# A fourth table for the scatter sums, and one-hot rows for chunks of six node blocks, in a graph network layer

## The chip, the core and the metric

The kernel runs on one core of one Trainium2 chip. The metric is the device time of one launch in microseconds (us). The engines have short names in what follows: PE is TensorE, DVE is VectorE, ACT is ScalarE, POOL is GpSimd and SP is SyncE; PEld is the loading of weights into PE. "Busy" is the time in which an engine executes an instruction that the profile counts.

## What is computed

A layer of a graph network over 12500 nodes with 64 features and 400000 edges, which come sorted by dst:

```python
h = maximum(layernorm(x), 0)
row, col = src, dst
edge_in = concatenate([h[col], edge_attr], axis=1)
flow_out = segment_sum(mlp2(edge_in, Wo1, bo1, Wo2, bo2) * (row < col), row)
flow_in = segment_sum(mlp2(edge_in, Wi1, bi1, Wi2, bi2) * (row > col), row)
out = x + mlp2(concatenate([flow_in, flow_out], axis=1), Wn1, bn1, Wn2, bn2)
```

`mlp2` is two dense layers (128 hidden, 64 out), each with bias and relu. An edge counts in one direction only, so it adds one row of 64 numbers to the sum of its node `row`, in a half of its own for each direction.

## The kernel before

**Stages.** The program has four blocks, one after another. `prepare` normalizes the nodes, projects them, stores the projections, builds key rows of the edges, and clears the tables of sums in device memory. `edge_phase` runs the two-layer network over the edges and adds up the results. `repair_phase` is skipped unless a flag says that an assumption on the edges' order failed. `node_phase` adds the tables and runs the last network, 14 steps of 7 x 128 nodes.

**Groups and two ways to add.** The edges go through in 782 groups of 512 (four tiles of 128). One step of the edge loop (a position `i` of the planner's order, class `Plan`) starts one group on every engine. DVE masks the edges (line 1096), PE transposes (1239), multiplies by the first weights (1263, 1266) and by the second (1253), ACT moves between PSUM and SBUF (1298, 1313, 1328). Then the results are added in one of two ways.

- 574 *scattered* groups: for each of the four tiles DVE makes a matrix of equal keys (`same`, 1134), PE adds rows of the same node (1275), ACT copies them out (`flow_sb`, 1335), DVE writes the target rows (`slot_u`, 1178), and POOL issues an indirect DMA that adds 128 rows of 256 bytes to a table in device memory (1387). Scatter number n goes to table n mod 3, and POOL waits in front of it until the last scatter on that table has landed (1386). `flow_sb` and `slot_u` are rings of `FLOWS` = 7 groups; DVE and ACT wait in them for the scatters of the group seven before (1177, 1334).
- 208 *sorted* groups, in 7 batches: their results are put in order by key with one-hot products (1226, 1345) and stored in a stash. Later the stash is read back in tiles, and each tile is multiplied into the sums of the node blocks that its keys can meet. This is the work of the *units*.

**Units, chunks, pairs, takes.** A chunk is a run of `CHUNK` = 4 node blocks of 128 nodes. A unit is one tile against one chunk. For it DVE writes a row of one-hots as wide as the chunk (`hot`, a ring of `HOT` = 16, line 1088: 512 columns of 16 bits where a chunk is full), and PE makes one matmul for each node block that the tile can meet (1206, 193 columns out of a 128 x 128 block of `hot`). Two neighbouring blocks form a pair, and a pair has one of three PSUM slots (`ps_s`, pair q in slot q mod 3). When all tiles have been through, DVE *takes* the pair: it waits for PE, reduces it, adds a count to `found` and adds it to `sums` (1053 to 1066). The matmul that opens pair q + 3 waits for the take of pair q (1204).

**Order.** Each engine runs its own list in order. In one step DVE does, among others, mask, `same`, `onehot`, `slot_u` and then the units' hots of this position, with the takes between them. PE does the first half of a position's units at the end of its step and the second half in the next step. Where a take stands on DVE is set in `lay_out`: `BEHIND` = 10 units behind the pair's last one, but before the first unit of pair q + 3.

**Clearing.** Each table is cleared in 15 pieces (14 of 448 KB and one of 32 KB) with at most three in flight: the first `EARLY` = 21 at the start on SP's queue, then one behind each of the 14 projection stores, the rest behind them and in front of the key store (519), and the last `LATE` = 9 on POOL's queue at the start of the edge phase. POOL's first scatter waits for all of them.

**Node phase.** In each step SP loads the step's part of all three tables (1790, a ring of 4 steps), DVE adds them (`pairs` 1821, `flow` 1826), adds the sorted sums (1830, 1832) and, three steps later, the result to `x` (1838). PE transposes and multiplies (1855, 1863, 1871, 1876).

Of the kernel before, what the change touches and what calls it, by code (L numbers as in the profile page):

```python
# [25 lines left out]
LATE = 9  # L26
CLEARING = 3
TABLES = 3
# [16 lines left out]
CHUNK = 4  # L45
TAIL = 2e-6
BEHIND = 10
FIN = 6
HOT = 16
# [40 lines left out]
class Plan:  # L90
# [70 lines left out]
    def lay_out(self, sh, ends):  # L161
# [3 lines left out]
        for batch in range(BATCHES):  # L165
# [13 lines left out]
            for h0, h1, kind in sorted(starts):  # L179
# [11 lines left out]
                for b in tiles:  # L191
                    blocks = [h for h in range(h0, h1) if low[b] < (h + 1) * P and high[b] > h * P]
                    mine.append({"chunk": chunk, "tile": b, "lot": FIRST_LOT[batch] + b // LOT, "width": (h1 - h0) * P,
                                 "blocks": [(h - h0, pairs[(h - h0) // 2], (h - h0) % 2) for h in blocks]})
# [14 lines left out]
        for q, pair in enumerate(self.pairs):  # L209
            after = min(pair["last"] + BEHIND, len(self.units) - 1)  # L210
            if q + 3 < len(self.pairs):
                after = min(after, self.pairs[q + 3]["first"] - 1)
# [19 lines left out]
def gnn_kernel(nc, x, src, dst, ea, Wo1, bo1, Wo2, bo2, Wi1, bi1, Wi2, bi2, Wn1, bn1, Wn2, bn2, out):  # L232
# [18 lines left out]
    with ExitStack() as ctx:  # L251
# [29 lines left out]
        with ExitStack() as edges:  # L281
            keep["cols"] = edges.enter_context(nc.sbuf_tensor("cols", [P, sh.groups, FIELDS], I16))
            keep["count"] = edges.enter_context(nc.sbuf_tensor("count", [P, GROUP], U16))
# [67 lines left out]
def prepare(nc, sh, keep, x, src, dst, Wo1, bo1, Wo2, bo2, Wi1, bi1, Wi2, bi2, Wn1, bn1, Wn2, bn2,  # L351
# [15 lines left out]
    with ExitStack() as ctx:  # L367
# [109 lines left out]
        def _(sp):  # L477
# [17 lines left out]
            for s in range(steps):  # L495
# [4 lines left out]
                clear_tables(sp, keep["zeros"], pieces, tables_zeroed, EARLY + s, EARLY + s + 1)  # L500
# [16 lines left out]
            clear_tables(sp, keep["zeros"], pieces, tables_zeroed, EARLY + steps, len(pieces))  # L517
# [11 lines left out]
        def _(pool):  # L529
# [6 lines left out]
            pool.iota(count[:], pattern=[[1, GROUP]], base=0, channel_multiplier=0,  # L536
# [118 lines left out]
        def _(dve):  # L655
# [102 lines left out]
            for b in range(SB):  # L758
                nc.vector.scalar_tensor_tensor(order_r[:, b, :].rearrange("q (t p) -> q p t", t=TILES),
                                               src_r[:, b, :].rearrange("q (p t) -> q p t", t=TILES), float(GROUP),  # L760
                                               count[:].rearrange("q (t p) -> q p t", t=TILES),
# [118 lines left out]
def edge_phase(nc, sh, plan, keep, ea, proj, row_keys, order_keys, stash, tables, late_pieces,  # L880
# [6 lines left out]
    with ExitStack() as ctx:  # L887
# [155 lines left out]
        def _(dve):  # L1043
# [24 lines left out]
            def multiply_in(u):  # L1068
# [19 lines left out]
                nc.vector.tensor_scalar(hot[:, u % HOT, 0:unit["width"]], keep["count"][:, 0:unit["width"]],  # L1088
# [630 lines left out]
def node_phase(nc, sh, keep, x_sb, x_again, sums, sums_back, sorted_out, out_parts, tables, out):  # L1719
# [11 lines left out]
    with ExitStack() as ctx:  # L1731
# [10 lines left out]
        pairs = sb("pairs", [P, 2, LOT])  # L1742
        flow = sb("flow", [P, 2, STEP, 2 * FEAT])
# [12 lines left out]
        tables_added = sem("tables_added")  # L1756
        inward_added = sem("inward_added")
# [25 lines left out]
        def _(sp):  # L1783
            def load(turn, k):
                s, r = turn * 4 + k, k % RING
                if not isinstance(s, int) or s >= RING:
                    sp.wait_ge(front_made, s - RING + 1)
                    sp.wait_ge(tables_added, s - RING + 1)
# [20 lines left out]
        def _(dve):  # L1809
# [4 lines left out]
            def step(turn, k):  # L1814
                s, r, r4 = turn * 4 + k, k % 2, k % RING
                static = isinstance(s, int)
                if not static or s < steps:
                    dve.wait_ge(parts_in[r4], (turn + 1) * (16 * TABLES))  # L1818
                    if not static or s >= 2:
                        dve.wait_ge(flow_added, s - 1)  # L1820
                    nc.vector.tensor_tensor(pairs[:, r, :], parts[:, r4, 0, :], parts[:, r4, 1, :],  # L1821
                                            ALU.add).then_inc(front_made, 1)
                    dve.wait_ge(front_made, s + 1)
                    if not static or s >= 2:
                        dve.wait_ge(flow_tr, s - 1)
                    nc.vector.tensor_tensor(flow[:, r, :, :].rearrange("p t n -> p (t n)"), pairs[:, r, :],  # L1826
                                            parts[:, r4, 2, :], ALU.add).then_inc(tables_added, 1)
                    nodes = bass.ds(s * STEP, STEP)
                    dve.wait_ge(tables_added, s + 1)
                    nc.vector.tensor_tensor(flow[:, r, :, 0:FEAT], flow[:, r, :, 0:FEAT], sums[:, nodes, :],  # L1830
                                            ALU.add).then_inc(inward_added, 1)
# [93 lines left out]
```

## Time and profile before

| | us |
|---|---|
| median of 3 runs | 4802.49 |
| lowest and highest run | 4794.92, 4816.24 |
| the profiled execution's own time | 4802.31 |
| its span, first to last instruction | 4800.5 |

| busy in the span | PE | PEld | DVE | ACT | POOL |
|---|---|---|---|---|---|
| us | 4240.8 | 3560.2 | 4050.8 | 3008.6 | 3799.6 |
| share | 88% | 74% | 84% | 63% | 79% |

The span falls into stretches that the tables below use: preparation until 169 us, the first scatter at 192 us, the first units at 656 us, and the node phase's loads from 4714 us. From 4409 to 4630.5 us the last and densest batch of units runs (positions 758 to 777). Idle time in front of an instruction is put down to what ended it; "issue" is idle time that no wait of the profile explains. A busy share is an average over stretches with different limits, so a row is to be read with the stretch that it is from. PE's time is that of pipelined instructions: matmuls in a row end closer together than one of them lasts.

### The profile page before, as it was taken

Reading aid. Unit: us, or ns where it says so; the run is one execution under the profiler, and the core shown is the slowest. Engines: PE = TensorE matmul, PEld = TensorE weight load, DVE = VectorE, ACT = ScalarE, POOL = GpSimd, SP = SyncE. Lnnn points to the kernel's source line nnn. Section 1 sums busy time; section 2 is a strip of 40 time slices with the busy share of each in tenths; the row PEclk is TensorE's granted clock in tenths of the full one; section 3 lists DMA queues with packets and bytes.
Section 4 is the critical chain, followed back from the end, with each engine's and each line's share of the span. In section 5 each row is a group of like instructions: output and inputs, shape, how many; then the busy total and the mean of one; then the engine's idle time right before and its main releaser. Section 6 shows DMA issues by size and latency. Waiting matters only on the chain. (4 is left out here: it accounts for less than half of the span.)

```text
span 4800.5 us, 121104 instructions
## 1 busy us (share of the span) xinstructions
PE 4240.8 (88%) x35383; PEld 3560.2 (74%) x35383; DVE 4050.8 (84%) x16118; ACT 3008.6 (63%) x6309; POOL 3799.6 (79%) x2349
## 2 busy tenths in 40 slices
PE   5688789999999999999999999999999999999865
PEld 4466567787777777777777778887778778888753
DVE  7666578888888888988888988899888899999964
ACT  4588766666666666666666666666666665554222
POOL 5588888888888888888888888888888888888751
PEclk9899999999999999999999999999999999999987
DMA  7877676666766666766667666667666666666456
GB/s 271 224 139 135 119 134 122 116 122 113 131 115 120 118 119 115 131 121 120 116 115 129 120 117 122 114 119 131 118 120 119 116 125 110 107 111 105 63 121 199
DMA packets 951619, 609.82 MB, mean 127 GB/s; under 512 B 706960, under 2 KB 834197, under 8 KB 948636
## 3 DMA queue, kind: packets, MB, share of 16 engines
q1 hardware_dynamic: 492312, 475.77, 34.8%
q0 software_dynamic: 331296, 79.09, 28.0%
q10 hardware_dynamic: 127370, 47.16, 4.0%
q8 instruction: 312, 5.11, 0.4%
q14 instruction: 329, 2.70, 0.2%
HBM read 435.57 MB, written 166.11 MB: 125 GB/s over the span
## 5 line engine op out<-in xcount | busy, mean ns | idle before, releaser
L1387 POOL DMA_INDIRECT flow<-flow_sb,slot_u x2296 | 3707.5, 1615 | 808.7 <-issue 629.9
L1206 PE MATMUL ps_s<-tile_sb,hot 128*128 128x193 bf16 x14988 | 1528.1, 249 | 273.4 <-DVE hot L1088 250.6
L1206 PEld LDWEIGHTS ps_s<-tile_sb,hot 128*128 128x128 bf16 x14988 | 1276.7, 99 | 463.9 <-DVE hot L1088 419.9
L1088 DVE TENSOR_SCALAR hot<-count,offset 128x512 bf16<-128x512 uint16 (+2 forms) x4479 | 1419.3, 377 | 6.8 <-DVE offset L1082 0.2
L1253 PE MATMUL ps_z<-w_second,hidden 128*128 128x128 f32 x6256 | 854.9, 281 | 57.3 <-ACT hidden L1328 56.8
L1253 PEld LDWEIGHTS ps_z<-w_second,hidden 128*128 128x128 f32 x6256 | 779.3, 196 | 78.4 <-ACT hidden L1328 77.9
L1263 PE MATMUL ps_h<-maskedT,w_edge 128*128 128x512 f32 x1564 | 826.2, 610 | 0.0
L1298 ACT ACTIVATE maskedT<-ps_t 128x512 f32<-128x512 f32 x782 | 460.6, 589 | 537.3 <-PE ps_t L1239 527.8
L1275 PEld LDWEIGHTS ps_f<-both,same 128*128 128x128 f32 x4592 | 605.7, 192 | 209.3 <-issue 189.3
L1328 ACT ACTIVATE hidden<-ps_h 128x512 f32<-128x512 f32 x782 | 461.4, 590 | 380.1 <-PE ps_h L1266 376.8
L1134 DVE SCALAR_TENSOR_TENSOR same<-keys_sb,col,tri 128x128 f32<-128x128 uint16 x2296 | 669.2, 343 | 0.0
L1360 ACT ACTIVATE signs<-order_sb,order_col 128x512 bf16<-128x512 f32 x832 | 591.6, 714 | 100.7 <-ACT in_order L1345 100.7
L1275 PE MATMUL ps_f<-both,same 128*128 128x64 f32 x4592 | 576.4, 268 | 0.6 <-ACT flow_sb L1335 0.6
L1096 DVE TENSOR_TENSOR masked<-edges_sb,cols 128x512 f32<-128x512 f32 x782 | 530.9, 679 | 9.8 <-DMA edges_sb<-in_edge_attr 9.7
L1313 ACT ACTIVATE both<-ps_z 128x512 f32<-128x512 f32 x782 | 462.9, 592 | 83.6 <-PE ps_z L1253 82.0
L1239 PE MATMUL ps_t<-ident,masked 128*128 128x128 f32 x3128 | 481.6, 277 | 34.3 <-DVE masked L1096 34.3
L1317 ACT ACTIVATE ps_z<-b_second 128x512 f32<-128x512 f32 x781 | 469.9, 602 | 25.4
L1119 DVE COPY_PREDICATED both<-cols,both 128x256 f32<-128x256 int16 x782 | 343.4, 439 | 138.9 <-ACT both L1313 138.5
L1345 ACT ACTIVATE in_order<-ps_o 128x390 bf16<-128x390 f32 x416 | 206.9, 497 | 300.7 <-PE ps_o L1226 294.4
L1239 PEld LDWEIGHTS ps_t<-ident,masked 128*128 128x128 f32 x3128 | 355.0, 143 | 53.4 <-DVE masked L1096 40.8
L1178 DVE TENSOR_SCALAR slot_u<-kept,spare 128x4 uint32<-128x4 f32 x574 | 142.3, 248 | 295.0 <-DMA flow<-flow_sb,slot_u 254.4
L1226 PE MATMUL ps_o<-parts_of,place_of 128*128 128x195 bf16 x3328 | 354.0, 248 | 38.6 <-ACT in_order L1345 37.7
(133 smaller groups left out, 3679.9 us busy)
## 6 DMA issues: line engine op xcount, KB each, us to landing
keys_sb<-row_keys SPq DMA_DIRECT2D x574, 256.0 KB
edges_sb<-in_edge_attr SPq DMA_DIRECT2D x782, 128.0 KB
order_sb<-order_keys SPq DMA_DIRECT2D x208, 256.0 KB
stash<-in_order ACTq DMA_DIRECT2D x208, 196.0 KB
tile_sb<-stash SPq DMA_DIRECT2D x104, 392.0 KB
flow<-flow_sb,slot_u POOLq DMA_INDIRECT x2296
keys_sb<-row_keys SPq DMA_DIRECT2D x208, 128.0 KB
window<-proj SPq DMA_DIRECT2D x782, 31.5 KB
```

The costliest lines, as they stand in the source:

```text
L1088: nc.vector.tensor_scalar(hot[:, u % HOT, 0:unit["width"]], keep["count"][:, 0:unit["width"]], offset[:, c % 2, at:at + 1], None, ALU.is_e ...
L1096: nc.vector.tensor_tensor(masked[:, n % MASKEDS, :, :, :], edges_sb[:, n % 4, :, :].unsqueeze(2).to_broadcast([P, TILES, 2, FEAT]), cols[: ...
L1134: last = nc.vector.scalar_tensor_tensor(same[:, k % SAMES, t, :], keys_sb[:, r, 0, t * P:(t + 1) * P], col[:, k % 4, t:t + 1], tri[:], ALU ...
L1206: last = nc.tensor.matmul(ps_s[:, q % 3, side * SPAN:(side + 1) * SPAN], hot[:, u % HOT, b * P:(b + 1) * P], tile_sb[:, unit["lot"] % FIN, ...
L1239: last = nc.tensor.transpose(ps_t[:, t * P:(t + 1) * P], masked[:, a % MASKEDS, t, :, :].rearrange("p d f -> p (d f)"), ident[:])
L1253: last = nc.tensor.matmul(ps_z[:, t * P:(t + 1) * P], hidden[:, c % 2, t * P:(t + 1) * P], keep["w_second"][:], start=False, stop=(t == TI ...
L1263: nc.tensor.matmul(ps_h[:], keep["w_edge"][:], maskedT[:, b % 2, :], start=True, stop=False)
L1275: last = nc.tensor.matmul(ps_f[:, t * FEAT:(t + 1) * FEAT], same[:, k % SAMES, t, :], message(d)[:, t, :], start=True, stop=True)
L1313: act.activation(both[:, c % BOTHS, :, :, :].rearrange("p t d f -> p (t d f)"), ps_z[:], ACT.Relu).then_inc(both_made, 1)
L1317: act.activation(ps_z[:].rearrange("p (t n) -> p t n", t=TILES), keep["b_second"][:].unsqueeze(1).to_broadcast([P, TILES, 2 * FEAT]), ACT. ...
L1360: act.activation(signs[:, t % 2, :], order_sb[:, k % 2, :], ACT.Sign, bias=keep["order_col"][:, group, t:t + 1], accum_out=rank[:, k % 2, ...
L1387: pool.indirect_dma_start(out=tables[c], out_offset=bass.IndirectOffsetOnAxis(ap=slot_u[:, k % FLOWS, t:t + 1], axis=0), in_=flow_sb[:, k ...
```

## The change

There are four tables instead of three (`TABLES`). Tile t of a group now always goes to table t, and a scatter waits for the fourth scatter before it. The fourth table is cleared in preparation with the others, two pieces instead of one behind each projection store (`PER_STEP`). In the node phase a fourth part is loaded in each step and DVE has one more addition, `others`, of the third and the fourth part; several semaphores there are merged into `front_made` and `flow_added`.

A chunk has six node blocks instead of four. A unit's hot row is up to 768 columns wide, and DVE writes only the columns from the first block to the last that the tile can meet. The ring of hots has 11 places instead of 16. Takes stand up to 6 units behind the pair's last one instead of 10, and they may now stand behind the first unit of pair q + 3: up to `HOT` - 5 = 6 units behind it, within the same position.

```diff
+PER_STEP = 2
-TABLES = 3
+TABLES = 4
-CHUNK = 4
+CHUNK = 6
-BEHIND = 10
+BEHIND = 6
-HOT = 16
+HOT = 11
...
-                    mine.append({"chunk": chunk, "tile": b, "lot": FIRST_LOT[batch] + b // LOT, "width": (h1 - h0) * P,
+                    mine.append({"chunk": chunk, "tile": b, "lot": FIRST_LOT[batch] + b // LOT,
+                                 "from": blocks[0] - h0, "to": blocks[-1] + 1 - h0,
...
             if q + 3 < len(self.pairs):
-                after = min(after, self.pairs[q + 3]["first"] - 1)
+                first = self.pairs[q + 3]["first"]
+                after = min(after, first + HOT - 5, self.at_position[self.units[first]["position"]][-1])
...
-                clear_tables(sp, keep["zeros"], pieces, tables_zeroed, EARLY + s, EARLY + s + 1)
+                clear_tables(sp, keep["zeros"], pieces, tables_zeroed, min(EARLY + PER_STEP * s, len(pieces)),
+                             min(EARLY + PER_STEP * (s + 1), len(pieces)))
...
-            clear_tables(sp, keep["zeros"], pieces, tables_zeroed, EARLY + steps, len(pieces))
+            clear_tables(sp, keep["zeros"], pieces, tables_zeroed, EARLY + PER_STEP * steps, len(pieces))
...
-            pool.iota(count[:], pattern=[[1, GROUP]], base=0, channel_multiplier=0,
+            pool.iota(count[:], pattern=[[1, CHUNK * P]], base=0, channel_multiplier=0,
...
-                nc.vector.tensor_scalar(hot[:, u % HOT, 0:unit["width"]], keep["count"][:, 0:unit["width"]],
+                needed = slice(unit["from"] * P, unit["to"] * P)
+                nc.vector.tensor_scalar(hot[:, u % HOT, needed], keep["count"][:, needed],
                                         offset[:, c % 2, at:at + 1], None, ALU.is_equal).then_inc(hot_made, 1)
...
+        others = sb("others", [P, 2, LOT])
...
-                    sp.wait_ge(front_made, s - RING + 1)
-                    sp.wait_ge(tables_added, s - RING + 1)
+                    sp.wait_ge(front_made, (s - RING + 1) * 3)
...
                     nc.vector.tensor_tensor(pairs[:, r, :], parts[:, r4, 0, :], parts[:, r4, 1, :],
                                             ALU.add).then_inc(front_made, 1)
-                    dve.wait_ge(front_made, s + 1)
+                    nc.vector.tensor_tensor(others[:, r, :], parts[:, r4, 2, :], parts[:, r4, 3, :],
+                                            ALU.add).then_inc(front_made, 1)
+                    dve.wait_ge(front_made, (s + 1) * 3 - 1)
...
                     nc.vector.tensor_tensor(flow[:, r, :, :].rearrange("p t n -> p (t n)"), pairs[:, r, :],
-                                            parts[:, r4, 2, :], ALU.add).then_inc(tables_added, 1)
+                                            others[:, r, :], ALU.add).then_inc(front_made, 1)
...
-                    pe.wait_ge(inward_added, s + 1)
-                    pe.wait_ge(flow_added, s + 1)
+                    pe.wait_ge(flow_added, (s + 1) * 2)
```

## Rows read from the trace of the kernel before

**Rows 1.** The page's first part: busy time, share of the span, instructions

```profile
PE 4240.8 (88%) x35383; PEld 3560.2 (74%) x35383; DVE 4050.8 (84%) x16118; ACT 3008.6 (63%) x6309; POOL 3799.6 (79%) x2349
```

**Rows 2.** Stretches: length, engines' busy time (count), granted clock, DMA share, GB/s

```profile
192.00:656.00 464.00, 372.14 (x2498) 283.50 (x2496) 282.73 (x1243) 373.24 (x846) 386.71 (x239) 0.97 0.74 135
656.00:3800.00 3144.00, 2928.17 (x25090) 2478.60 (x25091) 2777.02 (x11398) 2098.99 (x4483) 2618.43 (x1619) 0.99 0.68 120
3800.00:4409.00 609.00, 580.11 (x5193) 504.56 (x5190) 578.85 (x2372) 352.59 (x725) 506.39 (x316) 0.99 0.65 111
4409.00:4630.50 221.50, 184.40 (x1674) 158.04 (x1672) 208.79 (x831) 55.52 (x100) 152.05 (x97) 0.95 0.45 67
...
4714.00:4800.50 86.50, 64.87 (x364) 46.05 (x364) 54.47 (x70) 26.94 (x28) 0.00 (x0) 0.84 0.77 271
```

**Rows 3.** Groups by line: count | busy, mean ns | idle before, releasers

```profile
L1387 POOL DMA_INDIRECT flow<-flow_sb,slot_u x2296 | 3707.5, 1615 | 808.7 <-issue 629.9 <-DMA flow<-flow_sb,slot_u 108.1 <-ACT flow_sb L1335 62.7
L1206 PE MATMUL ps_s<-tile_sb,hot 128*128 128x193 bf16 x14988 | 1528.1, 249 | 273.4 <-DVE hot L1088 250.6 <-DVE found L1062 19.9 <-issue 0.3
L1088 DVE TENSOR_SCALAR hot<-count,offset 128x512 bf16<-128x512 uint16 (+2 forms) x4479 | 1419.3, 377 | 6.8 <-DVE offset L1082 0.2
...
L1057 DVE TENSOR_REDUCE added_up<-ps_s 128x128 f32<-128x384 f32 (+1 forms) x320 | 171.8, 537 | 39.2 <-PE ps_s L1206 39.0
```

**Rows 4.** Line 1387, the scatters: durations (ns); idle time before them, times

```profile
L1387 POOL DMA_INDIRECT flow<-flow_sb,slot_u x2296: 1549/1556/3543, 192.3 to 4700.7; - x192
...
  issue: 629.9, 2018
  DMA flow<-flow_sb,slot_u: 108.1, 204
```

**Rows 5.** Waits of POOL, 656 to 3800: us in total, times, longest

```profile
POOL flow L1387 <- DMA flow<-flow_sb,slot_u: 64.3, 135, 1.9
```

**Rows 6.** Waits of POOL, 4409 to 4630.5

```profile
POOL flow L1387 <- ACT flow_sb L1335: 42.5, 13, 8.3
```

**Rows 7.** Waits of POOL, 4630.5 to 4714

```profile
POOL flow L1387 <- DMA flow<-flow_sb,slot_u: 14.6, 6, 5.5
POOL flow L1387 <- ACT flow_sb L1335: 7.9, 2, 5.1
```

**Rows 8.** Waits of DVE, 656 to 3800

```profile
DVE slot_u L1178 <- DMA flow<-flow_sb,slot_u: 159.1, 88, 4.5
```

**Rows 9.** Waits of DVE, 3800 to 4409

```profile
DVE slot_u L1178 <- DMA flow<-flow_sb,slot_u: 3.7, 3, 2.3
```

**Rows 10.** Waits of PE, 4409 to 4630.5

```profile
PE ps_s L1206 <- DVE hot L1088: 18.0, 28, 2.3
PE ps_s L1206 <- DVE found L1062: 17.0, 8, 3.2
```

**Rows 11.** Stretches, line 1088 (hots) alone: DVE busy (count), then as above

```profile
3800.00:4409.00 609.00, 258.89 (x822) 0.99 0.65 111
4409.00:4630.50 221.50, 115.19 (x360) 0.95 0.45 67
```

**Rows 12.** Timeline of DVE, two places: start, us, instructions merged (xcount)

```profile
678.64 0.98 DVE L1088 TENSOR_SCALAR hot<-count,offset 128x128 bf16<-128x128 uint16 x5
...
2405.07 2.02 DVE L1088 TENSOR_SCALAR hot<-count,offset 128x512 bf16<-128x512 uint16 x6
```

**Rows 13.** Timeline of DVE, node phase: a step's start and the next one's

```profile
4747.77 0.62 DVE L1838 SCALAR_TENSOR_TENSOR x_kept<-ps_out,x_kept 128x448 f32 x1 [0.36 <-PE ps_out L1876]
4748.31 1.08 DVE L1821 TENSOR_TENSOR pairs<-parts 128x896 f32<-128x896 f32 x1
...
4752.13 0.62 DVE L1838 SCALAR_TENSOR_TENSOR x_kept<-ps_out,x_kept 128x448 f32 x1 [0.30 <-PE ps_out L1876]
```

**Rows 14.** Timeline of SP's queue: the key store that closes preparation

```profile
158.83 1.24 SPq L519 DMA_DIRECT2D key_cols<-key_col  x1
```

**Rows 15.** Stretches, columns as in rows 2: 30 us of the node phase

```profile
4732.00:4762.00 30.00, 28.46 (x151) 20.00 (x151) 24.75 (x33) 12.77 (x14) 0.00 (x0) 0.87 0.97 365
```

More of the change, by code:

```diff
@@ L282, in gnn_kernel @@
             keep["cols"] = edges.enter_context(nc.sbuf_tensor("cols", [P, sh.groups, FIELDS], I16))
-            keep["count"] = edges.enter_context(nc.sbuf_tensor("count", [P, GROUP], U16))
+            keep["count"] = edges.enter_context(nc.sbuf_tensor("count", [P, CHUNK * P], U16))
             keep["rank_row"] = edges.enter_context(nc.sbuf_tensor("rank_row", [P, GROUP], I16))
@@ L760, in _ @@
                                                src_r[:, b, :].rearrange("q (p t) -> q p t", t=TILES), float(GROUP),
-                                               count[:].rearrange("q (t p) -> q p t", t=TILES),
+                                               count[:, 0:GROUP].rearrange("q (t p) -> q p t", t=TILES),
                                                ALU.mult, ALU.add).then_inc(order_made, 1)
@@ L1755, in node_phase @@
         outward_in = sem("outward_in")
-        tables_added = sem("tables_added")
-        inward_added = sem("inward_added")
         flow_added = sem("flow_added")
@@ L1819, in step @@
                     if not static or s >= 2:
-                        dve.wait_ge(flow_added, s - 1)
+                        dve.wait_ge(flow_added, (s - 1) * 2)
                     nc.vector.tensor_tensor(pairs[:, r, :], parts[:, r4, 0, :], parts[:, r4, 1, :],
                                             ALU.add).then_inc(front_made, 1)
-                    dve.wait_ge(front_made, s + 1)
+                    nc.vector.tensor_tensor(others[:, r, :], parts[:, r4, 2, :], parts[:, r4, 3, :],
+                                            ALU.add).then_inc(front_made, 1)
+                    dve.wait_ge(front_made, (s + 1) * 3 - 1)
                     if not static or s >= 2:
@@ L1826, in step @@
                     nc.vector.tensor_tensor(flow[:, r, :, :].rearrange("p t n -> p (t n)"), pairs[:, r, :],
-                                            parts[:, r4, 2, :], ALU.add).then_inc(tables_added, 1)
+                                            others[:, r, :], ALU.add).then_inc(front_made, 1)
                     nodes = bass.ds(s * STEP, STEP)
-                    dve.wait_ge(tables_added, s + 1)
+                    dve.wait_ge(front_made, (s + 1) * 3)
                     nc.vector.tensor_tensor(flow[:, r, :, 0:FEAT], flow[:, r, :, 0:FEAT], sums[:, nodes, :],
-                                            ALU.add).then_inc(inward_added, 1)
+                                            ALU.add).then_inc(flow_added, 1)
                     nc.vector.tensor_tensor(flow[0:out_parts, r, :, FEAT:2 * FEAT],
```

## The prediction

> **What bounds the kernel now.** I read the page's busy shares first: PE, DVE and POOL are all near 80 to 90% [rows 1], so the shares alone decide nothing. The table by stage [rows 2] comes next. Almost all of the span is the edge phase, and there POOL does one thing: 2296 indirect scatters, four for each of 574 scattered groups. One takes 1.556 us at the median, and the ordinary gap in front of one is 629.9 / 2018 = 0.31 us [rows 4]. That makes 1.86 us a scatter, 2296 x 1.86 = 4270 us. The scatters run longer than the median by 3707.5 - 2296 x 1.556 = 135 us in all [rows 3], and POOL's idle time above the ordinary gap is 808.7 - 2296 x 0.31 = about 100 us [rows 3, 4]. These make up the 4510 us from the first scatter's start at 192.3 to the last one's end at about 4702 [rows 4]: **POOL paces the edge phase** and can win about 100 us at most, unless its scatters get shorter.
>
> Is somebody else the bound anywhere? From 656 to 3800 DVE stands 159.1 us in front of slot_u, waiting for old scatters to land [rows 8]: the ring of 7 groups (FLOWS) is full and DVE is held back by POOL. From 3800 to 4409 that wait is 3.7 us [rows 9] and DVE is busy 578.85 of 609 us [rows 2]: it just keeps up. From 4409 to 4630.5 the roles change. POOL stands 42.5 us waiting for flow_sb [rows 6], that is for the chain through DVE and PE, because the last 20 steps carry 360 hot instructions [rows 11], 18 a step. So there are three different limits: POOL's own pace with its waits for tables; DVE and PE in the last 220 us; and the node phase, where PE, DVE and the DMAs are all close [rows 2, 15].
>
> **Part 1, the fourth table.** A scatter waits until the last one on its table has landed. With three tables that is the third one before it, with four the fourth: each wait gets 1.86 us more. DMA landings end 204 of POOL's gaps, 108.1 us [rows 4]; 6 of them with 14.6 us lie after 4630.5 [rows 7]. The other 198 hold 93.5 - 198 x 0.31 = 32 us above the ordinary gap. From 656 to 3800 the longest whole gap is 1.9 us [rows 5], 1.6 above the ordinary one, so 1.86 us more covers it: I take **-31 us** (ends 0, if the landings are late by throughput, and -32). Of the last 6 gaps, 14.6 - 6 x 0.31 = 12.7 us is excess; the longest keeps 5.5 - 0.31 - 1.86 = 3.3 us, the others go: **-9 us** (ends 0 and -13).
>
> **Part 2, the one-hot rows.** By evaluating the planner's own formulas with both sets of constants: 4479 units become 3278, 188 chunks 128, and the columns written fall from 17487 blocks of 128 to 14988, exactly the number of matmuls that read them, which stays. 5 hots of 128 columns take 0.98 us in a row, 6 of 512 take 2.02 us [rows 12]: 0.196 and 0.337 us each, so 0.047 us a block and 0.149 us for the instruction. This gives 1494 us before, where the page has 1419.3 [rows 3], and 3278 x 0.149 + 14988 x 0.047 = 1193 us after; scaled by 1419/1494 about **285 us less DVE work**. Ends: by blocks alone 1419 x 2499/17487 = 203, by instructions alone 1201 x 0.317 = 381. That a row of 768 columns follows the same line is not seen in the trace; it lies in these ends.
>
> Most of it buys nothing: while DVE waits for POOL it will only wait longer. It counts where DVE is late. The 822 hots from 3800 to 4409 [rows 11] are positions 660 to 757 of the planner's order; it puts 819 units with 3192 blocks there before and 604 with 2721 after: 0.95 x (215 x 0.149 + 471 x 0.047) = 51 us of DVE's 578.85 us. So DVE enters the last stretch with the ring full again, which by 4409 it wasn't; I estimate one group and a bit more in stock, **-8 us** (one group is 4 x 1.86 = 7.4 us; ends 0 and -12). In the last stretch (positions 758 to 777, 360 units before) 92 hots and 201 blocks fewer are 0.95 x 23 = 22 us of DVE, 208.79 -> about 187 of 221.5 us; PE is busy 184.40 us there and stands 35.0 us for DVE's hots and takes [rows 2, 10]. Both then need about 186 us, and two engines that hand to each other at every take don't reach it: I take 200, **-21 us** (ends -5, if PE's stalls stay, and -32). These two can't give more than POOL's starving, 42.5 + 7.9 us less 15 ordinary gaps = 46 us [rows 6, 7].
>
> **Takes.** BEHIND goes from 10 to 6 units and the bound moves from "before the first unit of pair q+3" to "up to 6 units after it". 250 of the 369 takes now stand on DVE behind that unit's hot, so PE can arrive at a PSUM slot that isn't taken. Queued behind a take on DVE are the next hots and the next step; PE waits for both. From the end of a pair to the opening of its slot PE has a median of 10 matmuls (20 before). A matmul is 1528.1/14988 = 0.10 us [rows 3], so about 1 us, and a take's reduce is 0.54 us [rows 3]; one that comes late costs PE 17.0/8 = 2.1 us [rows 10]. I price the takes at nothing, since hots made ahead give PE its work meanwhile, and since PE is idle 216 us from 656 to 3800 [rows 2]; without that cover it is the slower rival below. HOT falls from 16 to 11 slots, about as many matmuls (54 and 50).
>
> **Part 3, what it costs.** Preparation clears 51 pieces instead of 36, 15 more, of 448 KB but for one. Two instead of one stand in SP's queue behind each projection store, then two more, in front of the key store at 158.83 [rows 14], on which the edge phase waits. Most of it fits in the steps' gaps; at the end some 0.9 to 1.4 MB is still in front, at 365 GB/s [rows 15] 2.5 to 4 us: **+4 us** (ends 0 and +10). The node phase loads 56 tiles, not 42, and adds "others" once a step. A step of DVE is 4752.13 - 4747.77 = 4.36 us with 0.30 idle [rows 13], so 4.06 us of its own, and a 128x896 add follows another after 1.1 us: 5.15 us. DVE passes PE's 4.36 us and **becomes the node phase's bound**: ten steps x 0.8 = 8 us, the first four steps 1.1 us each, of which PE's later pace hides about 3, and the first tile's fourth load about 2 us (448 KB at 365 GB/s [rows 15] or at half of it). Together **+12 us** (ends +8 and +20; at 365 GB/s [rows 15] 4 x 0.46 MB are 5.0 us a step, so the DMAs run out next, just beside DVE). One more satisfied wait for each group on DVE and ACT: at most 0.1 us x 20 groups = 2 us in the last stretch, within the ends. The wider iota and the merged semaphores are nothing.
>
> **Sum**, against the profiled execution's own 4802.3 us (span 4800.5, median of the runs 4802.5, so no correction): -31 - 9 - 8 - 21 + 4 + 12 = -53, **4750 us**. Ends of the parts: -32 - 13 - 44 + 8 = -81 gives 4721; 0 - 5 + 30 gives 4827, which needs all of them bad at once.
>
> **A rule against the trace.** Scatters before the first hot take 386.71/239 = 1.618 us; from 4409 to 4630.5, where hots fill 115.19 of 221.5 us, 152.05/97 = 1.567 us [rows 2, 11]. So hots don't lengthen scatters here. The Trainium skill, DMA: Bandwidth & Descriptors, section SWDGE vs HWDGE vs iDMA, says that POOL writes its descriptors into SBUF state from which DVE locks it out in a two-port mode; by that, fewer hots would shorten scatters too. By the rows the sum stays as it is; by the rule it would gain what rival (d) works out. The trace doesn't agree with it for these hots.
>
> **Rivals.** (a) *The tail doesn't follow*: PE, not DVE, is what the last stretch waits for, and only the tables' waits go: -31 - 9 + 16 = -24, 4778, and with a dearer node phase 4786. For it: PE's clock and work there don't change and 184.40 us is near. Against: PE's idle time there is named after DVE. 0.20. (b) *The landings are late by throughput*: the DMA engines are busy 0.65 to 0.74 before the last stretch [rows 2], the waits only move: -29 + 16 = -13, 4789. Against: waits are under 2 us and rare. 0.10. (c) *Slower*: three pairs of a chunk hold all three PSUM slots, so PE stands at each opening until DVE has made its last hots and taken the pair. With 1.0 us at each of 369 pairs, 369 us, less PE's spare 216 + 29 us before 4409 and 35 after, about +90, less 40 for the tables, plus 16: 4870. It decides from about 0.8 us a pair on. For it: the 250 takes behind the hot; against: hots ahead. 0.09. (d) *Scatters get shorter with the hots* (the lock above): 285/1419 of the 135 us excess, -27 more: 4723. The two stretches speak against it. 0.04. The forecast has 0.57.
>
> **How the numbers follow.** About 0.5% (24 us) is what can be told from no change. The forecast's own range is 4722 to 4782. Faster by more than that: 0.53 of the forecast, 0.08 of (a), 0.02 of (b), 0.04 of (d), 0.67. Slower: (c) and 0.01. The rest, 0.23, is within 0.5%. The range 4718 to 4800 takes in (a), (b), (d) and leaves out (c) and the corners.
>
> **What would show it.** Right: POOL's gaps ended by DMA fall from 204 to some 20; the median scatter stays 1.556 us; hots 3278 with about 1135 us; the last 20 steps take about 200 us; the node phase is bound by DVE, steps of 5.1 us; the edge phase starts 4 us later. Wrong: PE's waits for "found" grow beyond 100 us, DMA-ended gaps stay above 100, or the slot_u wait of DVE vanishes from the middle of the edge phase.

## The result, and the profile after

The changed kernel takes 4789.1 us (median of 20 runs, 4777.4 to 4800.4), the kernel before beside it 4797.0 us (20 runs, 4784.3 to 4816.2). The ratio is 0.998, with a 95% interval of 0.997 to 0.999: 8 us less, within the 0.5% called no change, where 4750 us and a gain of 53 us were predicted. The profiled execution after took 4777.4 us (span 4775.7), the lowest of its 20; the one of before, 4802.3, lies 5 us above its median. So the traces differ by 25 us where the medians differ by 8.

The page after, engines' busy time, which answers to [rows 1]:

```profile
PE 4236.9 (89%) x35383; PEld 3566.1 (75%) x35383; DVE 3740.1 (78%) x14871; ACT 3006.7 (63%) x6309; POOL 3850.9 (81%) x2349
```

DVE lost 311 us of work (285 were planned, all of them for the hots), and POOL gained 51 us that nobody had planned. The groups by line after, for [rows 3]:

```profile
L1392 POOL DMA_INDIRECT flow<-flow_sb,slot_u x2296 | 3760.0, 1638 | 723.0 <-issue 656.9 <-DMA flow<-flow_sb,slot_u 40.5 <-ACT flow_sb L1340 13.9
L1211 PE MATMUL ps_s<-tile_sb,hot 128*128 128x193 bf16 x14988 | 1517.3, 249 | 248.4 <-DVE hot L1093 187.1 <-DVE found L1066 58.4
L1093 DVE TENSOR_SCALAR hot<-count,offset 128x768 bf16<-128x768 uint16 (+5 forms) x3278 | 1091.1, 391 | 6.4 <-PE ps_s L1211 0.9
```

POOL's idle time in front of the scatters fell by 85.7 us (808.7 to 723.0), more than the 69 us that the terms of the edge phase had promised. But the same 2296 scatters are 23 ns longer each, 1638 for 1615: **52.5 us of longer scatters eat most of it**. The line's own view, for [rows 4] (durations are least/median/longest in ns):

```profile
L1392 POOL DMA_INDIRECT flow<-flow_sb,slot_u x2296: 1549/1568/3702, 196.8 to 4667.1; - x192
...
  DMA flow<-flow_sb,slot_u: 40.5, 112
```

Even the median moved, 1556 to 1568. The first scatter starts 4.5 us later, first to last start takes 38.1 us less (4508.4 to 4470.3), and what follows the last start takes 8.8 us more (99.8 to 108.6): together the 24.8 us between the spans. The stretches after, in the columns of [rows 2], the first of them still without hots, the later ones cut at the same positions of the planner's order:

```profile
196.00:641.00 445.00, 361.30 (x2473) 274.96 (x2472) 277.53 (x1218) 367.30 (x834) 372.84 (x235) 0.99 0.76 135
641.00:3800.00 3159.00, 2943.16 (x25134) 2494.15 (x25132) 2545.45 (x10482) 2103.31 (x4493) 2664.70 (x1622) 0.99 0.68 120
3800.00:4408.00 608.00, 578.58 (x5175) 505.51 (x5176) 520.08 (x2152) 352.42 (x727) 513.45 (x311) 0.99 0.65 110
4408.00:4605.00 197.00, 175.12 (x1670) 155.43 (x1667) 180.24 (x726) 55.50 (x101) 162.75 (x101) 0.98 0.52 78
```

Divide POOL's busy time by its count. Without hots a scatter got shorter: 372.84/235 = 1.587 us, 1.618 before. With hots it got longer: 1.643 (1.617 before) in the second stretch, 1.651 (1.603) in the third, 1.611 (1.567) in the last. In the first 4400 us nothing is left of the gain: the 759th of the 782 masks starts at 4401.0 us in both traces. What remains is the last stretch, 197 us for 221.5.

Waits from 641 to 3800, of POOL and of DVE (us in total, times, longest), for [rows 5, 8]:

```profile
POOL flow L1392 <- DMA flow<-flow_sb,slot_u: 21.0, 69, 0.3
...
DVE slot_u L1183 <- DMA flow<-flow_sb,slot_u: 337.5, 167, 5.1
```

The waits for tables are gone: what is still named after a DMA is the ordinary gap of 0.3 us. And DVE now stands 337.5 us for old scatters (159.1 before), so in this stretch DVE is not late; POOL is slow.

**What DVE does beside a scatter.** All 2296 scatters by whether hots and masks are among what DVE executes in their first 1.25 us, with their number and what they take above 1555 ns in all:

```
                     before          after
hots, no mask     937: 13.3 us    816: 47.0 us
a mask, no hot    471: 85.2 us    565: 98.2 us
both              325: 29.3 us    219: 31.9 us
neither           563:  9.5 us    696: 12.6 us
```

34 of the 52.5 us came beside hots without a mask: 14 ns a scatter before, 58 after. The largest part in both kernels is lost beside masks. It grew by 13 us because 94 more scatters meet a mask without a hot; each loses no more than before (174 ns for 181).

**Where a scatter meets a row of hots.** POOL and DVE before, about 4188 us (start, duration), and then after, about 3945 us:

```profile
4188.68 1.55 POOL L1387 DMA_INDIRECT flow<-flow_sb,slot_u  x1 [0.30 <-issue]
...
4188.02 2.85 DVE L1088 TENSOR_SCALAR hot<-count,offset 128x512 bf16<-128x512 uint16 x9
```

```profile
3945.78 1.67 POOL L1392 DMA_INDIRECT flow<-flow_sb,slot_u  x1 [0.30 <-issue]
...
3945.13 2.57 DVE L1093 TENSOR_SCALAR hot<-count,offset 128x768 bf16<-128x768 uint16 x7
```

Both scatters run beside hots alone. Taking all such scatters of each trace (in the first 1.25 us three hots or more of one width, and nothing else on DVE), and what they take above 1555 ns:

```
hots beside the scatter      scatters  median above 1555  over 25 ns above
before, 512 columns             183           1 ns             36%
after, 768 columns               66         141 ns            100%
```

The single hots of the row show more than the merged lines. In the row at 4188.02 of before one hot starts 0.51 us into the scatter, and the next not 0.26 us later, as in an undisturbed row, but 0.57: DVE stood and the scatter lost nothing. In the row of after hots start 0.09, 0.42 and 0.75 us into the scatter, the next 0.43 us later instead of 0.33: both lost. All hots of 512 columns in the trace of before say the same: of the 355 that start 0.5 to 0.6 us into a scatter 348 are over 50 ns longer than usual (0.63 us at the median for 0.34), of the 965 that start within its first 0.4 us none is. So against hots a scatter has a moment, from about 0.5 us after its start on, at which one engine has to wait for the other. Which one it is goes with the hots' start. For the scatters of the last table, by the first hot to start 0.3 us or more into the scatter (number of scatters, their median in ns above 1555; one without such a hot is left out):

```
this hot starts at (us)  0.30-0.35  0.35-0.425  0.425-0.50  from 0.50
before, 512 columns       10: 14     55: 43       7: 146     110: 0
after, 768 columns         1: 71     14: 89      32: 152      19: 167
```

Of the rows of before 110 in 183 stood where the scatter loses nothing; the rows of 768 columns found no such place. The Trainium skill, SBUF — State Buffer, section Who interferes with whom, says that DVE in a two-port mode and POOL share a pair of ports under a lock, that whoever issues first has it for its whole instruction while the other waits, and that "Issue order, not op shape, decides who blocks." The stretched hots and the stretched scatters agree with that as to the order; they differ as to the whole instruction, since a hot that met the moment became 0.29 us longer and not 1.55 us. No row here shows the ports themselves.

Masks show the same dependence on the start more sharply. Before, a mask (0.68 us) that starts about 0.4, 0.2 or 0.1 us ahead of a scatter costs it 166, 359 or 432 ns at the median (after: 167, 361, 454); one that starts 0.1, 0.2 or 0.3 us into it costs 90, 169 or 250 ns (61, 161, 229); one that starts 0.5 to 1.2 us into it costs 0 ns (9 after). No mask is longer than 0.74 us, so here only POOL waits. And a mask that starts 0.4 us ahead is over before the scatter is 0.5 us old, so against masks the scatter has an earlier moment too.

The extreme case, after, about 3468 us:

```profile
3468.59 3.15 POOL L1392 DMA_INDIRECT flow<-flow_sb,slot_u  x1 [0.30 <-issue]
...
3468.79 0.68 DVE L1101 TENSOR_TENSOR masked<-edges_sb,cols 128x512 f32<-128x512 f32 x1
3469.39 0.16 DVE L1158 SCALAR_TENSOR_TENSOR kept<-later,col 128x4 f32<-128x4 f32 x1
3469.48 0.34 DVE L1164 TENSOR_SCALAR onehot<-keys_sb,pid 128x512 bf16<-128x512 uint16 x1
3469.74 0.22 DVE L1183 TENSOR_SCALAR slot_u<-kept,spare 128x4 uint32<-128x4 f32 x1
3469.87 1.72 DVE L1093 TENSOR_SCALAR hot<-count,offset 128x768 bf16<-128x768 uint16 x5
3471.52 0.21 DVE L1115 CAST col<-cols 128x8 f32<-128x8 int16 x1
3471.59 0.43 DVE L1124 COPY_PREDICATED both<-cols,both 128x256 f32<-128x256 int16 x1
```

DVE runs without a break from the mask on, and the scatter ends (3471.74) only as the row of hots has ended. 25 scatters after and 30 before are over 2.15 us like this one.

### The profile page after: what moved, and what is told of

It is laid out like the page before. It is cut to its first block and busy times, and to the rows that moved or that the text cites. A ratio compares the mean times of both kernels' runs of the same rounds, so it can differ in the third digit from the quotient of the medians.

```text
span 4775.7 us, 118625 instructions
## 1 busy us (share of the span) xinstructions
PE 4236.9 (89%) x35383; PEld 3566.1 (75%) x35383; DVE 3740.1 (78%) x14871; ACT 3006.7 (63%) x6309; POOL 3850.9 (81%) x2349
## 5 line engine op out<-in xcount | busy, mean ns | idle before, releaser
L1392 POOL DMA_INDIRECT flow<-flow_sb,slot_u x2296 | 3760.0, 1638 | 723.0 <-issue 656.9
L1211 PE MATMUL ps_s<-tile_sb,hot 128*128 128x193 bf16 x14988 | 1517.3, 249 | 248.4 <-DVE hot L1093 187.1
L1093 DVE TENSOR_SCALAR hot<-count,offset 128x768 bf16<-128x768 uint16 (+5 forms) x3278 | 1091.1, 391 | 6.4 <-PE ps_s L1211 0.9
```

Source lines behind the costliest of these rows:

```text
L1093: nc.vector.tensor_scalar(hot[:, u % HOT, needed], keep["count"][:, needed], offset[:, c % 2, at:at + 1], None, ALU.is_equal).then_inc(hot ...
L1211: last = nc.tensor.matmul(ps_s[:, q % 3, side * SPAN:(side + 1) * SPAN], hot[:, u % HOT, b * P:(b + 1) * P], tile_sb[:, unit["lot"] % FIN, ...
L1392: pool.indirect_dma_start(out=tables[c], out_offset=bass.IndirectOffsetOnAxis(ap=slot_u[:, k % FLOWS, t:t + 1], axis=0), in_=flow_sb[:, k ...
```

## The experiments

The ratios are to the kernel before, run on the same chip, with 95% intervals. Theory A: with a fourth table more scatters are under way, and the waiting has moved into them. Theory B: hots wider than 512 columns hold them up. C, D, E and F came as these fell, and stand in the expectations. A mean of the scatters' duration is from one trace of each kernel; two kernels with the same common hots, before and the first experiment, differ by 6 ns in it.

**1. The tables alone.**

```diff
-CHUNK = 6
+CHUNK = 4
-BEHIND = 6
+BEHIND = 10
-HOT = 11
+HOT = 16
-                                 "from": blocks[0] - h0, "to": blocks[-1] + 1 - h0,
+                                 "from": 0, "to": h1 - h0,
```

(and the old bound of a take.) Expected:

> The four tables and the clearing and node phase that go with them; the hots as they were (chunks of 4 node blocks, whole rows of up to 512 columns, 4479 of them, takes where they were). Theory A (the waiting has moved into the scatters: with four tables more of them are under way at once, so each takes longer on POOL): the mean scatter stays at 1.638 us as after the change, busy 3760 us, and without the relief from the hots the time is 4797 or more. Theory B (the hots of 640 and 768 columns hold scatters up, the tables don't): the mean scatter is 1.61 to 1.62 us, busy 3690 to 3720 us, the gaps that a DMA ended fall to about 40 us, and the time is 4797 - 40 + 16 = 4773 us.

Measured: 4763.4 us, ratio 0.992 (0.990 to 0.993). Its scatters:

```profile
L1391 POOL DMA_INDIRECT flow<-flow_sb,slot_u x2296 | 3694.0, 1609 | 766.8 <-issue 648.0 <-ACT flow_sb L1339 66.9 <-DMA flow<-flow_sb,slot_u 36.7
```

**Theory A falls**: four tables don't lengthen scatters. Half of the change is faster than the whole.

**2. The one-hot rows alone**, with three tables:

```diff
-TABLES = 4
+TABLES = 3
-PER_STEP = 2
+PER_STEP = 1
...
```

> The one-hot rows of the change (chunks of 6, only the columns a tile meets, 3278 hots, the later takes, ring of 11) with three tables, and the clearing and node phase of before. Theory A: the mean scatter is as before, 1.615 us, busy 3708 us, about 200 gaps ended by a DMA with 108 us; the tail's 29 us come off: 4768 us. Theory B: the mean scatter is about 1.64 us, busy about 3760 us, with the DMA gaps still there in part: 4797 + 52 - 25 = about 4820 us, less what the longer scatters take off the gaps, so 4800 to 4825.

Measured: 4820.9 us, ratio 1.003 (1.002 to 1.005).

```profile
L1392 POOL DMA_INDIRECT flow<-flow_sb,slot_u x2296 | 3780.8, 1647 | 761.6 <-issue 648.5 <-DMA flow<-flow_sb,slot_u 85.2 <-ACT flow_sb L1340 21.6
```

The longer scatters come with the hots. A change that takes 324 us off DVE's busy time (4050.8 to 3727.0) makes this kernel slower.

**3. The change, with hots of 5 and 6 blocks in two instructions.**

```diff
+                middle = (unit["from"] + unit["to"]) // 2 if unit["to"] - unit["from"] > 4 else unit["to"]
+                for b0, b1 in ((unit["from"], middle), (middle, unit["to"])):
...
```

> After the change, with each hot of 5 or 6 blocks (294 and 1739 of them) written by two instructions, of 2 + 3 or 3 + 3 blocks, so none has more than 512 columns. DVE gets 2033 x 0.149 = about 300 us more, so hots are as dear as before. Theory A: the scatters stay at 1.638 us; the time is 4789 or up to 20 us more, as the relief in the last stretch goes. Theory B: the mean falls to 1.61 to 1.62 us, 40 to 50 us of busy time go, some 20 of them are lost again in the last stretch: 4755 to 4775 us.

Measured: 4812.6 us, ratio 1.002 (1.001 to 1.004).

```profile
L1396 POOL DMA_INDIRECT flow<-flow_sb,slot_u x2296 | 3766.2, 1640 | 743.9 <-issue 645.8 <-ACT flow_sb L1344 43.9 <-DMA flow<-flow_sb,slot_u 40.7
```

**Theory B falls** as it was put: hots of 384 columns hold scatters up as long in sum. 48 scatters are over 2.15 us, 27 of them beside unbroken rows of eight to fourteen hots (none of the 30 of before), since the split doubles the number of hots in a row.

**4. The masks in four instructions of 128x128** (line 1101), after the change.

```diff
+                for t0 in range(0, TILES, TILES // 4):
+                    t1 = t0 + TILES // 4
+                    last = nc.vector.tensor_tensor(
+                        masked[:, n % MASKEDS, t0:t1, :, :],
...
```

> After the change, with each mask (the product of edge features and masks, two inputs in f32, 128x512, 680 ns) written by four instructions of 128x128. DVE gets 782 x 3 x 0.15 = about 350 us more. Theory C (a scatter is held up by the one DVE instruction it meets, in proportion to how long that instruction's columns last, and the mask is the longest): about 950 scatters meet a mask and are some 170 ns longer, so 100 to 160 us of scatter time go and the mean falls to 1.57 to 1.595 us; DVE is then close to POOL's pace, and the time is 4700 to 4770. Theory A: the mean stays at 1.638 us and the time is 4789 or more. Theory B, if only hots matter: the mean stays at 1.63 us.

Measured: 4763.6 us, ratio 0.991 (0.989 to 0.993).

```profile
L1395 POOL DMA_INDIRECT flow<-flow_sb,slot_u x2296 | 3744.2, 1631 | 731.2 <-issue 652.0 <-DMA flow<-flow_sb,slot_u 41.9 <-ACT flow_sb L1343 25.4
```

Beside a mask without a hot the scatters lose 72.2 us in all for 98.2. The time is in C's range, but its reason is mostly missing: the mean fell by 7 ns, not 43 to 68. Its profiled execution is the slowest of its five (4770.8 us) and that of the change the fastest of its 20, so these two traces differ by 6.7 us where the medians differ by 26; the rest of the gain is not explained. Scatters 0.3 to 0.6 us above the usual went from 122 to 17, but those over 2.15 us from 25 to 70: the split empties one bin and fills the other, and which property of four short instructions in a row does it was not tested.

**5. Chunks of 4 with only the needed columns**, four tables (the first diff without its last pair).

> Four tables and chunks of 4 as in the kernel with the tables alone, but each hot writes only the columns its tile meets (17487 blocks fall to 14988, hots of 1 to 4 blocks, still 4479). DVE has 2499 x 0.047 = about 117 us less than there, and no hot is longer. Theory D (what a scatter loses to a run of hots hangs on when in the scatter the hots begin; the hots of 512 columns come every 0.263 us, and with that step most scatters lose nothing): the step is now mixed, so the mean scatter rises above 1.609 us, to 1.62 or 1.635, and the 117 us of DVE bring little: 4755 to 4785 us. Theory E (the scatters are longer after the change because of chunks of 6, the later takes and the shorter ring): the mean stays at or below 1.609 us and the time falls by the relief of the last stretch, to 4740 to 4755 us.

Measured: 4749.7 us, ratio 0.990 (0.988 to 0.991).

```profile
L1391 POOL DMA_INDIRECT flow<-flow_sb,slot_u x2296 | 3708.8, 1615 | 745.9 <-issue 649.2 <-ACT flow_sb L1339 45.3 <-DMA flow<-flow_sb,slot_u 38.5
```

Between D and E: the mean rises by 6 ns, less than D wanted, and the waits for flow_sb fall from 66.9 to 45.3 us. It does not differ from the first experiment beyond the intervals.

**6 and 7. Other widths with the rest as it was.** Tables alone, hots cut to 384 columns; and the change, hots cut to 512:

```diff
-                needed = slice(unit["from"] * P, unit["to"] * P)
+                needed = slice(unit["from"] * P, min(unit["to"], unit["from"] + 4) * P)
```

> The tables alone (chunks of 4, old takes, ring of 16), but no hot writes more than its first 384 columns: the fourth block is left out of the result, and nothing else changes but a clearing of the hots once at the start. DVE has about 4291 x 0.034 = 145 us less to do and each hot is shorter, in a row they come every 0.229 us in place of 0.263. Theory B (wide hots hold the scatters up) and theory E (chunks, takes and ring do): the mean scatter is at or below 1.609 us. Theory D (the step of the hots against the 1.86 us of the scatters): the mean rises, to 1.625 to 1.645 us, though every hot is shorter.

> After the change (chunks of 6, late takes, ring of 11), but no hot writes more than 512 columns: the fifth and sixth blocks are left out of the result, and the hots are cleared once at the start. In a row most hots then come every 0.263 us, as before the change. Theory D and theory B: the mean scatter falls to 1.605 to 1.615 us, and the time by about 60 us, to 4720 to 4740. Theory E: the mean stays at 1.638 us and only the last stretch gains, 4770 to 4785 us.

Because blocks are left out of the sums, the kernel's own count of rows doesn't add up and it runs its second pass after the first, so their times (14943 and 14925 us) hold both passes; line 1392 or 1393 of the first pass can be compared. Of the first, then of the second:

```profile
L1392 POOL DMA_INDIRECT flow<-flow_sb,slot_u x2296 | 3718.3, 1619 | 740.3 <-issue 660.3 <-ACT flow_sb L1340 34.4 <-DMA flow<-flow_sb,slot_u 34.3
```

```profile
L1393 POOL DMA_INDIRECT flow<-flow_sb,slot_u x2296 | 3713.0, 1617 | 724.6 <-issue 654.3 <-DMA flow<-flow_sb,slot_u 36.7 <-ACT flow_sb L1341 25.7
```

**E falls**: with chunks of 6, late takes and the short ring, 512 columns bring the mean from 1638 back to 1617. And shorter hots are not better: 384 columns in place of 512 make it 1619 for 1609, though less than D expected; scatters 50 to 150 ns above the usual go from 270 to 624. Some 270 stand there in every run with whole masks, no breaks between hots and 512 columns as its common hot (269 before, 269 and 276 in the fifth and seventh), 550 to 630 in those where it has 384 or 768 columns. What the scatters beside hots without a mask lose in all goes the same way: 13.3 us before, 14.8, 12.3 and 13.8 in the first, fifth and seventh; 47.0 after the change and 49.9 in the second; 44.8 in the third and 26.6 in the sixth. How much DVE works does not order these: it is busy 4050.8 us before (13.3) and 4050.0 in the third (44.8). Hots of 512 columns follow each other every 0.263 us, of 384 every 0.229, of 768 every 0.329. The scatters beside rows of 384 columns, sorted by the hots' start as above:

```
this hot starts at (us)  0.30-0.35  0.35-0.425  0.425-0.50  from 0.50
third experiment           9: 71    121: 75      25: -3      49: 10
sixth experiment           6: 47     20: 75      23: -2      35: 9
```

So it is not the width alone, but **where a row's step puts the hots against a scatter's moment**: where many scatters stand, the loss at the same start is the same in both runs (75 and 75 ns, 10 and 9), and they differ in how often each start comes.

**8. A break after every hot**, in the changed kernel.

```diff
+                if u:
+                    dve.wait_ge(hot_made, u)
```

> After the change, with one more wait on DVE ahead of every hot: until the hot before it has ended. In a row the 768-column hots come every 0.33 us and each starts 0.08 us before the one before has ended; with the wait they can't overlap, so a row has a gap after each hot, and DVE gets about 3278 x 0.1 to 0.15 = 330 to 490 us more. Theory F (a scatter is held until there is a break in DVE's row of instructions): the scatters shorten, to a mean of 1.58 to 1.60 us. Theory D: they change with the step of the hots, to either side, and stay within 1.60 to 1.65 us. The time is 4789 + 20 to 80 us, since the last stretch is DVE's.

Measured: 4808.1 us, ratio 1.002 (1.001 to 1.004).

```profile
L1394 POOL DMA_INDIRECT flow<-flow_sb,slot_u x2296: 1549/1555/2080, 194.8 to 4698.0; - x192
...
L1394 POOL DMA_INDIRECT flow<-flow_sb,slot_u x2296 | 3670.5, 1599 | 842.5 <-issue 641.8 <-ACT flow_sb L1342 149.2 <-DMA flow<-flow_sb,slot_u 39.0
```

The scatters fell by 89.5 us in sum, the median is back at 1555, and the longest is 2080 ns: none is over 2.15 us. The mean stands at the border of F's range and D's and doesn't separate them; that the long scatters are gone speaks for F. But DVE is 0.2 us slower per hot in a row, and POOL now stands 149.2 us for flow_sb, 13.9 without the breaks: DVE has become the bound of the last part.

**9. The same break only below position 600.**

```diff
+                if u and unit["position"] < 600:
+                    dve.wait_ge(hot_made, u)
```

> After the change, with the wait of a hot for the end of the hot before it, but only for units of positions below 600 of the planner's 778. With that wait on every hot, scatter 1800 began 3428.7 us after the first one, against 3494.0 without, but the part from there took 1074.5 us against 976.3, since DVE was the bound. Theory F (breaks in DVE's rows let the scatters in sooner; DVE has the time for them as long as POOL is the bound): the first part as with the wait, the second as without, 65 us less than after the change: about 4725 us, with a mean scatter of 1.605 to 1.615 us. If instead DVE enters the second part without the stock of finished groups that it had, the last stretch takes that back: 4750 to 4770 us.

Measured: 4729.7 us, ratio 0.987 (0.985 to 0.989), **the fastest of all, and faster than both kernels**.

```profile
L1394 POOL DMA_INDIRECT flow<-flow_sb,slot_u x2296 | 3701.8, 1612 | 727.8 <-issue 650.8 <-DMA flow<-flow_sb,slot_u 43.2 <-ACT flow_sb L1342 19.8
```

Two lines of code gave 59 us (4789.1 to 4729.7; the kernel before took 4797.0 and 4795.4 beside them) by making the less loaded engine slower. The same 3400 us of the edge phase, from 200 to 3600, in the changed kernel and then in this one (POOL's busy time and count come fifth):

```profile
200.00:3600.00 3400.00, 3107.21 (x25882) 2600.97 (x25881) 2655.39 (x11017) 2329.24 (x5024) 2866.05 (x1753) 0.99 0.69 122
```

```profile
200.00:3600.00 3400.00, 3134.61 (x26257) 2621.04 (x26256) 2843.24 (x11160) 2360.35 (x5090) 2857.09 (x1783) 0.99 0.69 124
```

1783 scatters for 1753: 30 x 1.94 = 58 us, as much as the whole gain. DVE's busy time rose by 188 us at no cost.

**10 and 11. Two tries to add to the fifth kernel**: the break on every second hot below position 600, and the masks in four.

> Four tables, chunks of 4 and the needed columns alone, with the same wait on every second hot below position 600. DVE pays some 1720 x 0.2 = 340 us there, and stood about 450 us for old scatters and for ACT. Theory F: the long scatters (26 are over 2.15 us, with 29 us above the usual 1.555) go, and the mean falls from 1.615 to about 1.60 us: 4749.7 - 30 = about 4720 us. Theory D (only the step of the hots counts): the step of 0.263 us, which fits, is broken by every second hot, the mean rises and the time is 4755 to 4775 us.

> Four tables, chunks of 4 and the needed columns alone, with each mask in four instructions of 128x128. After the change, splitting the masks took 16 us of busy time off the scatters and 26 us off the time, at 164 us more of DVE. Here the hots leave DVE less room: the scatters should lose the same 16 us or somewhat more, and the last stretch, where flow_sb is waited for 45 us, should lose some 10 us again through DVE: 4735 to 4760 us. If masks of 680 ns hold scatters up one by one, the bin of 0.3 to 0.6 us above the usual (134 scatters, 57 us) empties.

Measured: 4750.2 us, ratio 0.991 (0.989 to 0.993), mean 1609 ns; and 4759.6 us, ratio 0.994 (0.992 to 0.996), mean 1608 ns. Neither beats the fifth (0.990). With the break scatters over 2.15 us fell from 26 to 9, as F says, but those 0.15 to 0.3 us above the usual rose from 125 to 167, as D says; 14 us of scatters were won, and 16 us more of waiting for flow_sb took them (61.2 us for 45.3). With the masks it was 18 us and 17 us: the bin 0.3 to 0.6 us above the usual emptied as expected (134 to 11), but scatters over 2.15 us rose from 26 to 49.

## Why the prediction was wrong, point by point

**The step that failed** is the sentence "hots don't lengthen scatters here", and with it "the median scatter stays 1.556 us": the sum gave the scatters' own duration no term, and it grew by 52.5 us. The argument compared the first stretch without hots (1.618 us a scatter) with the last one with hots (1.567) [rows 2, 11]. Two things were wrong with it. The stretches also differ in masks: line 1096 has 97 for 239 scatters in the first, 20 for 97 in the last, and in that trace a scatter that meets a mask without a hot loses 181 ns, one that meets hots without a mask 14. And hots of 512 columns, beside which the median scatter of a row loses 1 ns, stood for hots of 768, which weren't in the trace and cost 58 ns for each scatter beside them; the prediction said so of their price on DVE and not of what they do to POOL. For the hots of its own trace the sentence nearly held; carried to those of the change it did not. The 135 us above the median, which it had read, were the trace of the same thing, most of it beside masks, and were left unexplained.

**Tables**: right, and more than priced. -31 and -9 with +16 for the costs gave -24 us; the tables alone gave 0.992, -40 us. POOL's gaps fell by 41.9 us (808.7 to 766.8), and the scatters by 13.5. The gaps that a DMA ended held 108.1 - 204 x 0.31 = 45 us above the ordinary gap before and 40.5 - 112 x 0.31 = 6 us after: 39 us went, for the 40 of the sum. The mark for it was a bad one: not some 20 but 112 are still named so, which by the prediction's own words (above 100) would have meant that it was wrong, but those from 641 to 3800 are ordinary gaps. For the scatters' 13.5 us it had no term.

**Hots**: 1091.1 us of busy time for 1135. Relief: POOL's waits for flow_sb fell from 62.7 to 13.9 us, and the last stretch takes 197 us for the 200 forecast. So -21 was right (-24.5), and its cause too: from the 759th to the 779th mask it took 213 us before, 211 with the tables alone and 193 after. The price of a hot was read from a row that POOL had stretched: of the six hots at 2405.07 [rows 12] the last starts 0.51 us into a scatter and takes 0.65 us for 0.34, so the trace that priced the hots showed the two engines waiting for each other. The stock at 4409 (-8) can't be told apart, since the pace before it had changed.

**Takes**: priced at nothing. PE's waits for "found" rose from 19.9 to 58.4 us, below the 100 that would have been wrong, and PE's idle time in front of line 1211 still fell (273.4 to 248.4). Rival (c) did not come.

**Costs**: preparation 4.5 us for 4 (the first scatter starts at 192.7 to 197.7 us in the eleven kernels with four tables, at 189.1 and 192.3 in the two with three), the node phase 8.8 us for 12, bound by DVE as said. Two starts of the last addition of a step, after, for [rows 13]:

```profile
4727.27 0.61 DVE L1843 SCALAR_TENSOR_TENSOR x_kept<-ps_out,x_kept 128x448 f32 x1
...
4732.24 0.61 DVE L1843 SCALAR_TENSOR_TENSOR x_kept<-ps_out,x_kept 128x448 f32 x1
```

A step is 4.97 us, for 5.15, without a wait of DVE for PE.

**Rivals (a) and (b)** gave 4778 and 4789, and 4789.1 was measured: the numbers meet by luck. (a) wanted the last stretch to keep its length, and it lost 24.5 us; (b) wanted the waits for tables only to move, and 39 us of them went.

**Rival (d)** had the right thing in the wrong direction: what DVE does beside a scatter sets its length, but by when an instruction begins and whether the row has breaks, not by how much of DVE's time hots fill. With 23% less hot time the scatters got longer.

**What stays open**: why the rows begin where they do against the scatters. Rows of 384-column hots lost a median of 72 ns where the split doubled their number (third experiment) and 9 ns where it did not (sixth); the step is the same and so is the loss at the common starts, but the starts come in other numbers, so the step alone doesn't foretell the loss. Open too is by what rule POOL gets in between two instructions of DVE in the scatters over 2.15 us; the length of the unbroken row seems to play a part, and the breaks of the eighth changed it together with the starts.

## What to carry to other kernels

Read the mean, the median and the longest of the pacing instruction apart: here the 135 us between mean and median were mostly time lost beside another engine's instructions, and could have been sorted by what that engine did beside each scatter before any change was made. Before you make an engine beside it faster with larger instructions, ask for its instructions' start times against the pacing one's; less work there is no guarantee against holding it up. Where POOL issues indirect DMAs and DVE has time to spare, try a wait that breaks DVE's rows, only as long as DVE isn't the bound.

## What the runs showed of the hardware that was not expected

An indirect DMA's instruction on POOL took 1.55 us or up to 4.4 us (third experiment), and its loss goes with the start of DVE's instruction against its own: a mask of 0.68 us cost it 0 to 432 ns at the median, a row of 512-column hots 0 to 146. Hots in a row overlap by 0.08 us each, so their step is shorter than their listed duration: 0.229, 0.263 and 0.329 us for 384, 512 and 768 columns. A wait for the hot before turned that overlap into a gap of 0.107 us, some 0.2 us a hot in all, and shortened POOL's scatters by 39 ns each (1638 to 1599).
